# Another rule for placing the maxima among scores and values in a causal attention stage

## The edit

It alters only the order of steps in the third stage; no step is added or dropped. First a list `main` of all steps but those of the maxima is made, as before. Then each step of `main` gets the number of maxima units that stand ahead of it, in proportion to the columns that TensorE spends (`products_time`) against those that VectorE reads (`reading`; reading by `ct`, `fa`, `fb` counts against the maxima). Units can now stand ahead of each `pv` too, also between the two of a pair, and ahead of `ct`, `fa` and `fb`. The minimum lead of the maxima over the scores stays at 16 units, but is 2 for the last three steps, (0, 5), (0, 6) and (0, 7).

```diff
--- before.py
+++ after.py
@@ -15,6 +15,7 @@
 
 
 from contextlib import ExitStack
+import itertools
 
 import concourse.bass as bass
 from concourse import mybir
@@ -50,6 +51,7 @@
 NEG = -1e30
 RIGHT = "right"
 LEAD = 16
+LAST_LEAD = 2
 LAG = 3
 CT_LATER = 2
 EARLY = 3
@@ -164,6 +166,25 @@
 FINISH = [s[0] for s in STEPS if s[1] == PAIRS - 1]
 
 
+def reading(step):
+
+    kind = step[0]
+    if kind == "mx":
+        _, j, _, i, c, _ = step
+        return 64 + (BLK if c < j else (i + 1) * P)
+    return {"mr": 192, "ct": 640, "fa": 400, "fb": 400}.get(kind, 0)
+
+
+def products_time(step):
+
+    kind = step[0]
+    if kind in ("sx", "sxd", "pv"):
+        _, j, _, kt = step
+        columns = BLK - max(0, kt - TPB * j) * P
+        return columns + 128 if kind != "pv" else columns + columns // 2 + 64
+    return {"ct": 256, "fa": 384, "fb": 1024}.get(kind, 0)
+
+
 def stage3_plan():
 
     steps = STEPS
@@ -181,58 +202,64 @@
         maxima.append(("mr", *s))
         ends.append(len(maxima) + 6)
     maxima += turn
-    plan, done, products, extras, turns, batch = [], 0, [], [], [], 0
-
-    def units(upto):
-        nonlocal done
-        for u in maxima[done:upto]:
-            (turns if u[0] == "mt" else plan).append(u)
-        done = max(done, upto)
-
-    goals, n = [], 0
-    for group in GROUPS:
-        count = sum(TPB * (j + 1) for j, _ in group)
-        until = n + len(group)
-        after = (ends[until] if until < len(steps) else len(maxima)) - ends[n]
-        goals += [ends[n] + LEAD + k * after // count for k in range(count)]
-        n = until
+    main, first, limit, products, extras, batch = [], [], [], [], [], 0
     for n, s in enumerate(steps):
         count = TPB * (s[0] + 1)
+        first.append(len(main))
         for kt in range(count):
-            goal = min(len(maxima), max(goals.pop(0), ends[n] + LEAD))
-            loaded = n + NSTK - (n > 0)
-            if loaded < len(steps):
-
-                goal = min(goal, begins[loaded])
-            goal = max(done, goal)
-            units(max((done + goal) // 2, min(goal, ends[n])))
-            if ("mt", *s) in turns:
-                plan += turns
-                turns.clear()
-            plan.append(("sxd" if kt >= TPB * s[0] else "sx", *s, kt))
+            main.append(("sxd" if kt >= TPB * s[0] else "sx", *s, kt))
             if kt == count - 1 and n > 0 and n - 1 + NSTK < len(steps):
-                plan.append(("ld", *steps[n - 1 + NSTK]))
-            units(goal)
+                main.append(("ld", *steps[n - 1 + NSTK]))
             products.append(("pv", *s, kt))
             if kt % 2 and len(products) > LAG:
                 batch += 1
-                plan += turns
-                turns.clear()
                 both = [products.pop(0), products.pop(0)]
-                plan += both
+                main += both
                 _, j, p, last_kt = both[1]
                 ready = [x for t, x in extras if t <= batch][:2]
-                plan += ready
+                main += ready
                 del extras[:len(ready)]
                 if last_kt == TPB * (j + 1) - 1:
-                    plan.append(("cx", j, p))
+                    main.append(("cx", j, p))
                     extras.append((batch + CT_LATER, ("ct", j, p)))
                     if p == PAIRS - 1:
                         extras += [(batch + CT_LATER, (kind, j, i)) for i in range(TPB) for kind in ("fa", "fb")]
+            loaded = n + NSTK - (n > 0)
+            limit += [begins[loaded] if loaded < len(steps) else len(maxima)] * (len(main) - len(limit))
     final = steps[-1][0]
-    plan += turns + products + [("cx", *steps[-1])] + [x for _, x in extras] + [("ct", *steps[-1]), ("fa", final, 0)]
+    main += products + [("cx", *steps[-1])] + [x for _, x in extras] + [("ct", *steps[-1]), ("fa", final, 0)]
     for i in range(TPB):
-        plan += [("fa", final, i + 1)] * (i + 1 < TPB) + [("fb", final, i)]
+        main += [("fa", final, i + 1)] * (i + 1 < TPB) + [("fb", final, i)]
+
+    def total(amounts):
+        return list(itertools.accumulate(amounts, initial=0))
+
+    ahead = [min(len(maxima), end + (LEAD if n < len(steps) - 3 else LAST_LEAD)) for n, end in enumerate(ends)]
+    goals = [0] * first[0]
+    spent, given, used = total(map(reading, maxima)), total(map(products_time, main)), total(map(reading, main))
+    n = 0
+    for group in GROUPS:
+        until = n + len(group)
+        a, b = first[n], first[until] if until < len(steps) else len(limit)
+        units = (spent[ahead[until]] if until < len(steps) else spent[-1]) - spent[ahead[n]]
+        rate = (units + used[b] - used[a]) / (given[b] - given[a])
+        for k in range(a, b):
+            target = spent[ahead[n]] + rate * (given[k] - given[a]) - (used[k] - used[a])
+            goals.append(next((u for u, t in enumerate(spent) if t >= target), len(maxima)))
+        n = until
+    for n, k in enumerate(first):
+        goals[k] = max(goals[k], ahead[n])
+
+    plan, done, turns = [], 0, []
+    for k, s in enumerate(main):
+        goal = max(done, min(goals[k], limit[k])) if k < len(limit) else len(maxima)
+        for u in maxima[done:goal]:
+            (turns if u[0] == "mt" and k > first[0] else plan).append(u)
+        done = goal
+        if s[0] == "pv" and s[3] % 2 == 0 or ("mt", *s[1:3]) in turns:
+            plan += turns
+            turns.clear()
+        plan.append(s)
     return plan
 
 
```

## The computation

```python
q = (x @ W_q.T).reshape(b, s, 16, 16).transpose(0, 2, 1, 3)
c_kv = x @ W_dkv.T
k = (c_kv @ W_uk.T).reshape(b, s, 16, 16).transpose(0, 2, 1, 3)
v = (c_kv @ W_uv.T).reshape(b, s, 16, 16).transpose(0, 2, 1, 3)
scores = jnp.einsum('bhqd,bhkd->bhqk', q, k)
causal = jnp.arange(s)[:, None] < jnp.arange(s)[None, :]
scores = jnp.where(causal, -jnp.inf, scores)
attn = jax.nn.softmax(scores / np.sqrt(16).astype(np.float32), axis=-1)
ctx = jnp.einsum('bhqk,bhkd->bhqd', attn, v).transpose(0, 2, 1, 3).reshape(b, s, d)
out = ctx @ W_o_w.T + W_o_b
```

## Where the time went without the edit

| | |
|---|---|
| time, median of 3 (lowest, highest) | 984.25 us (982.29, 988.31) |
| the profiled execution's own time | 988.86 us |
| its span | 987.1 us |
| TensorE matmul busy | 857.9 us (87%) |
| VectorE busy | 662.7 us (67%) |
| ScalarE busy | 428.6 us (43%) |
| mean granted TensorE clock | 0.929 |

### One profiled run, no edit

One profiled execution on the slowest core, in us unless ns is written; L12 is line 12 of the kernel. 1 busy time (PEld: TensorE's weight loads), 2 busy tenths in 40 slices (PEclk: granted clock), 3 DMA queues, 4 the chain that ended last, 5 costly groups with the idle time before them and its releaser, 6 DMA issues. The chain is left out here.

```text
span 987.1 us, 17014 instructions
## 1 busy us (share of the span) xinstructions
PE 857.9 (87%) x5944; PEld 577.2 (58%) x5944; DVE 662.7 (67%) x1574; ACT 428.6 (43%) x624; POOL 236.6 (24%) x279
## 2 busy tenths in 40 slices
PE   4689989898858989887898899999998999999997
PEld 3578788687836878764644444544444544444445
DVE  5653846647577575746356786788887788888823
ACT  3331322323033232312235553567665566666773
POOL 3742734525144232411101110010100110101011
PEclk9799999999859999998758995999999999999998
DMA  9000000000131121240121221121101211121001
GB/s 309 1 0 2 0 2 0 1 1 1 45 105 65 64 78 60 91 146 31 64 76 48 67 66 33 56 66 43 59 17 43 67 35 54 42 83 34 18 2 43
DMA packets 26241, 49.81 MB, mean 50 GB/s; under 512 B 3312, under 2 KB 12272, under 8 KB 25376
## 3 DMA queue, kind: packets, MB, share of 16 engines
q1 hardware_dynamic: 26160, 48.72, 15.5%
HBM read 33.77 MB, written 14.81 MB: 49 GB/s over the span
## 5 line engine op out<-in xcount | busy, mean ns | idle before, releaser
L1181 DVE TENSOR_REDUCE mxp<-bank 128x1 f32<-128x512 f32 x384 | 243.7, 684 | 48.1 <-PE bank L745 46.9
L931 ACT ACTIVATE pr<-pairA 128x1024 f32<-128x1024 f32 (+1 forms) x160 | 150.5, 941 | 154.7 <-PE pairA L765 153.0
L785 PE MATMUL bank<-pr,vv 128*32 128x256 f32 (+1 forms) x2304 | 174.6, 392 | 0.9 <-ACT cxT L941 0.9
L1323 POOL TENSOR_SCALAR_AFFINE_SELECT pr<-pr 128x256 f32<-128x256 f32 x128 | 51.2, 408 | 440.3 <-ACT pr L931 440.0
L931 ACT ACTIVATE pr<-pairB 128x1024 f32<-128x1024 f32 (+2 forms) x160 | 136.2, 851 | 13.8 <-PE pairB L765 12.7
L1186 DVE CUSTOM_DVE_ANT_0 junk<-bank,cmask 128x128 bf16<-128x128 f32 (+3 forms) x256 | 116.6, 486 | 22.8 <-PE bank L745 22.3
L785 PEld LDWEIGHTS bank<-pr,vv 128*32 128x32 f32 x2304 | 68.0, 113 | 66.9 <-issue 30.9
L745 PE MATMUL bank<-ks_late,qs_late 48*128 48x512 f32 (+2 forms) x200 | 70.7, 416 | 11.0 <-DVE mxp L1181 6.8
L745 PE MATMUL bank<-ks_late,qs 48*128 48x512 f32 (+3 forms) x176 | 61.4, 405 | 10.1 <-DVE mxp L1181 6.4
L1280 POOL TENSOR_TENSOR hT<-hr,hT 128x512 fp32r<-128x512 f32 x36 | 46.4, 1291 | 95.8 <-ACT hT L852 95.8
L745 PE MATMUL bank<-ks,qs 48*128 48x512 f32 (+3 forms) x160 | 57.5, 442 | 13.1 <-DVE mxp L1181 7.2
(11 more groups left out here) (168 smaller groups left out, 1494.3 us busy)
## 6 DMA issues: line engine op xcount, KB each, us to landing
scr_q<-qks SPq DMA_DIRECT2D x24, 256.0 KB
scr_k<-qks SPq DMA_DIRECT2D x24, 256.0 KB
ks_late<-scr_k SPq DMA_DIRECT2D x10, 392.0 KB
qs<-scr_q SPq DMA_DIRECT2D x34, 96.0 KB
qs_late<-scr_q SPq DMA_DIRECT2D x30, 96.0 KB
ks<-scr_k SPq DMA_DIRECT2D x8, 294.0 KB
ks_late<-scr_k SPq DMA_DIRECT2D x8, 294.0 KB
ks<-scr_k SPq DMA_DIRECT2D x6, 392.0 KB
```

Source lines behind the costliest of these rows:

```text
L785: mm = pe.matmul(bank[0][32 * c:32 * c + 32, lo - hf * 2 * P:2 * P], vv[:, kt, 2 * p + e, :], pr[:, g % 4, e, lo:(hf + 1) * 2 * P], start= ...
L931: act.activation(pr[:, g % 4, :, off:], gu[g % 2][:, :, off:], ACT.Exp, scale=QK_SCALE)\
L1181: dve.tensor_reduce(to, scores[:], AX_X, ALU.max).then_inc(S["mx_red"], 1)
L1323: pool.affine_select(out=square, in_=square, compare_op=ALU.is_ge, fill=0.0, base=0, pattern=[[0, 2], [1, P]], channel_multiplier=-1).then ...
```

## On the chip

The kernel now needs 19.5% more time.

| | before | after |
|---|---|---|
| time, median (lowest, highest) | 985.33 us (982.29, 988.31), 4 runs | 1178.22 us (1176.64, 1213.09), 4 runs |
| ratio, 95% interval | | 1.1953 (1.1902 to 1.2003) |
| span profiled | 987.1 us | 1175.6 us |
| mean granted TensorE clock | 0.929 | 0.73 |
| TensorE busy | 857.9 us (87%) | 1074.0 us (91%) |

The kernel became 19.5% slower with the same 17,014 instructions. First the stretches of the changed kernel that answer to the earlier trace rows: us, busy of each engine (instructions), granted clock, DMA share, GB/s.

What follows compares the result with a forecast made beforehand. The prediction took TensorE to bound attention, with VectorE close behind. From 984.25 us it took 17 us for waits saved, added 8 for splits and 1 for the shorter lead: about 976 us, range 958 to 996.

Steps and rivals of the forecast that it cites:

- TensorE bounds attention, and it waits 27.1 us for banks that VectorE has to read: In attention, TensorE is the limit; its waits for banks VectorE has yet to read, 27.1 us, are what can be won.
- 16 to 18 of these 27.1 us go: In attention, dealing maxima by time was to remove 16 to 18 us of TensorE's 27.1 us of waits for banks.
- A split costs 0.05 us for each pair, at worst 0.25 us: A maximum between two value products was to cost TensorE 0.05 us for each of 160 pairs, 8 us; at worst 40 us.
- the worst case: Strongest way to slower: splits cost 0.25 us for each of 160 pairs, 40 us; with the late last row, about 998 us.
- The shorter lead costs 1 us: The last row of maxima, with transposition, copy and transfer just ahead of its scores, was to lose an estimated 1 us.
- The half clock is a doubt of some 12 us, coming or going: TensorE's clock was 0.50 from 500 us on; such a 25 us stretch coming or going was worth some 12 us.

## Review

### Why the prediction was wrong

**The main cause is TensorE's clock.** The changed kernel has TensorE at a granted clock of 0.50, which is 1.2 of 2.4 GHz, from about 494 to 904 us and again from about 965 to 1115 us. Its mean clock is 0.73 against 0.929, which is 635 us at the half clock (1175.6 x 0.27 / 0.5) against 140 us (987.1 x 0.071 / 0.5). In 40 us at half clock it does about 200 matmuls (170 to 213), and 341 at full clock; the kernel before did 305 to 348 in 40 us at full clock. The size fits: 1440 value products ran at half clock in the changed kernel and at full clock before, and from start to start they took 471.0 us instead of 290.2 us. That is 181 of the 193 us lost.

That the clock is the cause, and not the price of the order, was shown in two ways. With 384 full 128 x 128 products added to the same order the kernel took 1031.54 us instead of 1178.22 us, at a clock of 0.939; less the some 49 us that these products last, the changed order costs an estimated 982 us, about what the old order costs. And where traces of both orders are at full clock, the changed order is not slower: the same 848 value products took 155.2 us in it and 157.1 us in the old order.

**What in the change does it.** The new rule splits 140 of 160 pairs of value products, nearly all by maxima set between the two. With these kept out and all else of the change in place, the kernel took 998.9 us (0.6% over the kernel before, clock 0.90 to 0.934); with them kept out of every second pair, 1008 to 1035 us. The splits do not act by their number alone: 114 single splits in the old order gave 982.27 us, and 129 splits, 70 of them by two maxima, gave anything from 972.5 to 1046.9 us, with clocks from 0.946 to 0.851. Both kernels drop to half clock near 495 us; the old one was back at full clock by 527 us and the changed one only at 904 us. So the new order does not so much bring the half clock on as keep TensorE from leaving it.

**What the traces show of leaving it.** A whole pair of two full value products is 16 matmuls without a break, 1.86 us at half clock, over all rows and all four column groups. The old order has 128 such pairs, the changed one 11. In the eight profiled runs of this case attention has 21 stretches at half clock that begin before 975 us, of 3 to 410 us. Each ended within 5 us of the start of either a whole pair (16 of them) or of dense 128 x 128 products (5 of them). The changed kernel had no whole pair in its first slow stretch of 410 us. It had one in its second, at 1112.87 us, and there the clock came back:

```profile
1102.74 1.08 PE L812 MATMUL bank<-pr,vv 128*32 128x256 f32 x8
...
1112.87 1.93 PE L812 MATMUL bank<-pr,vv 128*32 128x256 f32 x16
...
1116.22 0.64 PE L812 MATMUL bank<-pr,vv 128*32 128x256 f32 x8
```

The kernel before left its second slow stretch in the same way:

```profile
612.30 1.93 PE L785 MATMUL bank<-pr,vv 128*32 128x256 f32 x16
...
616.03 1.07 PE L785 MATMUL bank<-pr,vv 128*32 128x256 f32 x16
```

Behind most whole pairs the clock stayed where it was: 8 of the 10 that the kernel before ran at half clock were not followed by a rise, nor was one of the three added dense blocks that ran at half clock, and with all pairs kept whole one stretch still lasted 72 us. So in these traces a whole pair is an occasion to return, and no more; the changed order takes nearly all of these occasions away. A maximum, which stands in their place, uses 48 of the 128 rows and stands alone between two value products, for 0.72 us at half clock. That this is why TensorE stays at half clock is the reading that fits best. It is not shown: apart from the added blocks, no run put dense work in at chosen places with the order fixed.

By the Trainium skill (TensorE: Matmul & The Clock Gate, "What's actually happening"), a hardware monitor sets the clock by how busy the array has lately been, to one of two levels. The two levels are what these traces show, 0.50 and 1.00. The same page ("HAM oscillation — how this bites in real kernels") puts a fall of the clock down to idle gaps of TensorE. Here the measurement decides otherwise for this kernel: the changed kernel had TensorE busy 39.15 to 40.00 of 40 us from 520 to 880 us, with no pause over 0.69 us, and stayed at 0.50, while the kernel before, idle for some 3.3 us in 40, ran at 1.00.

**The steps of the prediction, one by one.**

- *TensorE bounds attention, and it waits 27.1 us for banks that VectorE has to read.* Right as a reading of the profile.
- *16 to 18 of these 27.1 us go.* In the changed kernel they fell to 4.6 us. The half clock has a part in that, as it makes TensorE too slow to meet a full bank, but at full clock they go too: over 112 us at full clock the changed order waited 0.2 us for maxima and the old one 5.8 us. It is the splits that do this. With the pairs whole, 17.3 us of waits for the plain maxima were left of 21.5 us.
- *A split costs 0.05 us for each pair, at worst 0.25 us.* Two split products take 0.57 us each at full clock, 1.14 us, where a whole pair takes 1.00 us from start to start. That is 0.14 us, nearly three times the forecast and within the worst case. Waits saved and splits together came to about 1% at full clock (155.2 us against 157.1 us), where the forecast amounts to 0.8%. That nearness is in part luck, as more waits went than forecast and each split cost more.
- *The shorter lead costs 1 us.* It costs nothing and does nothing: the plan with the lead of 2 is step for step the plan with 16.
- *The half clock is a doubt of some 12 us, coming or going.* This is the step that failed, and it carries the whole miss. I took the slow stretches of the kernel before as chance events of fixed length. Their length depends on the order of the matmuls: two stretches of 31 and 27 us became two of 410 and 150 us. I priced the doubt by one stretch of the old order and left it out of the worst case, and so the worst case was 998 us when the measured time was 1178 us.

### What to carry to other kernels

When a profile has stretches at half clock, a change in the order of matmuls must be priced for them too: look at what TensorE did just before each of them ended, and ask whether the new order still has it. Here it was unbroken runs over all rows and columns. Setting matmuls of few rows one by one into such runs is a risk and not a sure loss: the old order bore 114 of them. Where it is done, read the mean granted clock over several runs, since one program gave 972.5 and 1046.9 us. Compare two orders at equal clocks, or a gain or loss of 1% may be the clock's alone. A test that tells clock from order is to add a few dense products: if more work makes the kernel faster, it was the clock. And compare the plans themselves before giving a constant a share of the result.

### What the runs showed of the hardware that I had not expected

In the changed kernel TensorE stayed at the half clock for 410 us with no pause over 0.69 us, and left its second slow stretch within about 3 us of the start of 16 unbroken matmuls of values at 1112.87 us. With dense products added, it left the half clock within about 4 us of the start of twelve of them (128 x 128, 256 columns) at 519.64 us. Neither kind of group was followed by a rise every time. At half clock TensorE is the only limit: VectorE's busy time fell from 33.43 to 23.20 us in 40. The same program, run again, went from 1178.22 us (median) to 1143.86 us by the clock: it stayed at full clock to 1021 us instead of 965 us, and its second stretch at half clock took 61 us instead of 150 us.
